# One scores step for both halves of the heads, softmax sums by products, normalization factors in the turn: two-layer transformer blocks and cross attention on eight cores

## The chip, the cores and the metric

The kernel runs on the 8 cores of one Trainium2 chip. Each core computes 8 of the 64 sequences, with no exchange between cores. The metric is the device time of one execution in microseconds (us), that of the slowest core. Engines are named as in the profile: PE (TensorE), DVE (VectorE), ACT (ScalarE), POOL (GpSimd), SP (SyncE, which issues most DMAs).

## What is computed

Per sequence of 128 tokens and 256 features: three attention layers with 8 heads of 32 features, then a cross attention with 16 heads of 16 features. Cut to what matters, one layer is

```python
scores = einsum('bhqd,bhkd->bhqk', q, k) / sqrt(dk)          # q and k by the same weights
sc = softmax(where(dam, scores, NEG)) * src_mask * dam
dist = sqrt(clip((sum(sc) - cumsum(sc)) * abs(i - j), 0))
te = clip(exp(-softplus(gamma) * dist), 1e-5, 1e5)
scores = softmax(where(dam & src_mask, scores * te, NEG))    # layer 2: first query's row is 0
x = layernorm(query + concat(scores @ v) @ oW.T + ob) * g1 + b1
x = layernorm(x + relu(x @ w1.T + c1) @ w2.T + c2) * g2 + b2  # layers 0 and 2 only
```

Layer 0 works on `ctx`, layer 1 on `x`, layer 2 takes queries and keys from layer 1 and values from layer 0. The cross attention takes its queries from layer 2, keys and values from `ctx`, has a padding mask and a last normalization.

## The kernel before, in words

A core treats its 8 sequences as 4 groups of 2 (256 tokens, `T`). Every engine has a written plan (`TENSOR_PLAN`, `SCALAR_PLAN`, `VECTOR_PLAN`, `POOL_PLAN`, `SYNC_PLAN`): a list of words `group.kind.arguments`, worked off in that order without any choice at run time, so a step that waits holds all that stands behind it on its engine. The four groups overlap in these plans. Semaphores carry the counts between engines; `Order` turns the lists into the numbers to wait for.

A layer *unit* `(l, pair)` holds the four heads of one half for both sequences: scores of 128x1024 in one of two PSUM buffers `scores_ps` (two banks each, by turns of the TensorE list). There are 24 layer units. Its steps:

- `scores` (PE, L852 to L885): four bf16 products lay the mask windows (L859), 16 fp32 products of 32 rows, 64 columns of weights and 128 moving columns add the scores (L873). An fp32 product is two records in the trace. Row half and PSUM bank go together, column half and sequence too (`quarters`).
- `max1` (DVE, L1224), `exp1` (ACT, L1085: eight activations with sums, one per head segment), `dist` (DVE, L1231 to L1236: reciprocal, scan of sums from the end), `x` (DVE, L1246: eight products by position and reciprocal), `ln`, `root`, `effect` (ACT, L1115 to L1125), `scores2` (DVE, L1259: times the scores; this frees the scores buffer), `select` (POOL, L1398), `max2` (DVE, L1267, L1268).
- `exp2` (ACT, L1085: eight activations with sums `z2`, in place in `X`), `pt` in two halves (PE, L897: three transposes each; copied to `probs_f` by ACT or DVE, L615).
- `recip` (DVE, L1273: 1 / `z2`), `widen` (POOL, L1415: spread over 32 columns a head), and in `att` (PE, `attend`) two transposes that turn this to features by queries (L915), then 16 products of 32 columns of values with 64 columns of probabilities (L919, L926). `spread` (ACT, L1137) copies the turned factors, `att` (DVE, L620) multiplies the two.

A cross unit `(3, sequence, half of features)` has eight heads. Its scores are four products of 64 rows with 512 columns (L883), against keys that `diag` (POOL or DVE, L675, four operations) has laid block by block in `xk_diag`, two slots; below them lie padding rows (L863). One `exp1` with sums makes the probabilities (L1085, `XX`); then come 8 transposes (L901), one transpose of factors (L931) and eight value products (L936). There are 16 cross units.

After the heads: `o` (PE, L947), `sums` (DVE: residual L1298, statistics L1305 and L1308, and a first pass (x - mean) x g, L1311), `dev` (POOL, L1425, L1427: the power -1/2), `tok` (DVE, L1325: times the deviation, plus b), `turn` (PE, four transposes L955, copied by ACT or DVE, L622), `up` and `half`/`down` (PE, L827, L997; hidden copied by ACT or DVE, L652, L654). There are 24 normalizations of two sequences each, four of them the last ones. `warm` steps are idle products that fill waits (L1005).

`exponentials_done`, `wait_turned` and `take` wait for exponentials, for a free buffer of `X` or `XX`, and for a filled PSUM bank of `gen_ps`. Where `tok` of a step is done, its consumers `turn` and the next `sums` follow.

Of the kernel before, what the change touches and what calls it, by code (L numbers as in the profile page):

```python
# [65 lines left out]
UNIT_KINDS = ("scores", "diag", "max1", "exp1", "dist", "x", "ln", "root", "effect", "scores2", "select", "max2", "exp2",  # L66
# [21 lines left out]
    0.k.0 0.warm.1.7 0.scores.0.1 0.scores.0.0 0.v.1 0.v.0 0.k.1 1.k.0 1.warm.1.3 0.vx 0.kx 0.scores.1.0 0.fold  # L88
    2.warm.1.4 0.scores.1.1 0.pt.0.1.0 0.pt.0.1.1 3.warm.0.13 0.pt.0.0.0 4.warm.0.3 0.pt.0.0.1 1.k.1 0.att.0.1
    0.att.0.0 1.v.0 1.scores.0.0 0.o.0 1.scores.0.1 0.pt.1.0.0 0.pt.1.0.1 6.warm.2.8 0.turn.0.1 7.warm.3.5 0.up.0.2  # L90
    0.pt.1.1.0 0.up.0.1 0.pt.1.1.1 0.up.0.0 0.att.1.0 0.up.0.3 0.att.1.1 1.scores.1.0 0.o.1 1.v.1 1.scores.1.1
    1.pt.0.0.0 0.half.0 0.turn.1.1 1.pt.0.0.1 0.down.0 1.pt.0.1.0 1.pt.0.1.1 0.k.2 1.att.0.1 1.att.0.0 1.kx
    0.scores.2.0 2.k.1 1.o.0 0.scores.2.1 1.pt.1.0.0 2.k.0 0.turn.0.2 1.pt.1.1.0 1.pt.1.0.1 0.v.2 1.turn.0.1 1.att.1.0
    1.pt.1.1.1 1.up.0.1 1.up.0.3 1.att.1.1 2.scores.1.1 1.up.0.2 1.up.0.0 0.pt.2.0.0 2.scores.1.0 0.pt.2.0.1 1.half.0
    0.pt.2.1.0 0.pt.2.1.1 2.v.0 0.att.2.0 0.att.2.1 2.v.1 0.o.2 1.down.0 1.o.1 2.scores.0.0 2.pt.1.1.0 0.turn.2.1
    2.pt.1.1.1 2.scores.0.1 0.up.2.0 0.up.2.1 0.up.2.2 0.up.2.3 0.half.2 2.pt.1.0.0 2.pt.1.0.1 0.down.2 1.turn.1.1
    3.k.1 1.turn.0.2 1.k.2 0.turn.2.2 2.att.1.1 0.q 2.att.1.0 0.scores.3.1.0 0.scores.3.1.1 2.pt.0.0.0 2.pt.0.1.0
    2.pt.0.0.1 2.o.1 2.pt.0.1.1 2.att.0.0 0.pt.3.1.0.0 0.pt.3.1.0.1 0.scores.3.0.0 2.att.0.1 0.pt.3.1.1.0 0.pt.3.1.1.1
    0.scores.3.0.1 2.o.0 0.att.3.1.0 1.scores.2.1 0.pt.3.0.0.0 0.att.3.1.1 0.pt.3.0.0.1 1.scores.2.0 2.turn.0.1
    2.turn.1.1 0.pt.3.0.1.0 1.v.2 2.up.0.2 2.up.0.1 0.pt.3.0.1.1 2.k.2 2.up.0.3 0.att.3.0.0 0.att.3.0.1 2.scores.2.0  # L100
    2.up.0.0 1.pt.2.1.0 3.scores.1.1 1.pt.2.1.1 2.half.0 2.down.0 1.pt.2.0.0 1.pt.2.0.1 1.att.2.1 1.vx 3.v.1 1.att.2.0
    2.scores.2.1 1.o.2 3.k.0 2.turn.0.2 3.scores.1.0 3.v.0 2.pt.2.0.0 1.turn.2.1 2.v.2 2.pt.2.0.1 3.pt.1.1.0 1.up.2.1
    1.up.2.0 3.pt.1.1.1 1.up.2.2 1.up.2.3 2.att.2.0 3.scores.0.1 1.half.2 2.pt.2.1.0 2.pt.2.1.1 1.down.2 3.scores.0.0
    2.att.2.1 3.att.1.1 3.pt.1.0.0 3.pt.1.0.1 2.o.2 1.turn.2.2 3.att.1.0 1.q 0.o.3 2.turn.2.1 3.o.1 2.up.2.0 2.up.2.3
    2.up.2.1 2.up.2.2 2.half.2 2.down.2 3.pt.0.1.0 3.turn.1.1 1.scores.3.0.1 3.pt.0.0.0 3.pt.0.0.1 3.pt.0.1.1 3.k.2
    1.scores.3.0.0 3.att.0.0 3.att.0.1 3.scores.2.0 3.o.0 1.pt.3.0.1.0 1.pt.3.0.1.1 2.kx 3.scores.2.1 2.turn.2.2
    3.turn.0.1 1.pt.3.0.0.0 1.pt.3.0.0.1 3.up.0.0 3.up.0.2 3.up.0.1 3.up.0.3 3.half.0 3.down.0 1.att.3.0.0
    1.scores.3.1.0 1.scores.3.1.1 1.att.3.0.1 3.pt.2.1.0 3.turn.0.2 2.q 3.v.2 3.pt.2.1.1 3.pt.2.0.0 3.pt.2.0.1
    2.scores.3.1.1 3.att.2.1 3.att.2.0 1.pt.3.1.0.0 1.pt.3.1.1.0 1.pt.3.1.1.1 1.pt.3.1.0.1 3.o.2 1.att.3.1.0
    2.scores.3.1.0 1.att.3.1.1 2.scores.3.0.0 2.pt.3.1.1.0 3.turn.2.1 2.pt.3.1.1.1 1.o.3 3.up.2.0 3.up.2.2 3.up.2.1  # L110
    3.up.2.3 3.half.2 3.down.2 2.pt.3.1.0.0 2.pt.3.1.0.1 2.vx 2.scores.3.0.1 2.att.3.1.1 3.turn.2.2 3.kx 3.q
    2.pt.3.0.0.0 2.att.3.1.0 3.scores.3.1.1 2.pt.3.0.0.1 2.pt.3.0.1.0 2.pt.3.0.1.1 3.scores.3.1.0 2.att.3.0.0
# [1387 lines left out]
```

## Time and profile before

| what | value |
|---|---|
| three runs | 408.41, 408.25, 385.48 us; median 408.25 |
| profiled execution | 386.0 us |
| its span on the slowest core | 384.3 us (cores: 380.9 to 384.3) |
| granted TensorE clock, mean of the cores | 0.984 to 0.989 |
| busy PE, DVE, ACT, POOL | 364.1, 341.9, 310.6, 107.5 us |

The span goes from the first to the last instruction. Busy time counts an engine once, however many of its instructions overlap; the records of matmuls overlap, so starts tell more than lengths. Idle time of an engine that is not the bottleneck costs nothing.

### The profile page before, as it was taken

The page shows a single profiled execution, that of the slowest core. Times are in us where ns is not written, and L with a number is a line of the kernel's source. Part 1 is how long each engine was busy: PE and PEld are TensorE (multiplying, and loading weights), DVE is VectorE, ACT ScalarE, POOL GpSimd, SP SyncE. Part 2 cuts the span into 40 slices and gives each one's busy share as a digit, 9 for nine tenths or more (in the row PEclk, how much of TensorE's full clock was granted, in tenths as well). Part 3 has the DMA queues.
Part 4 walks back from the last instruction along what each step waited for, and adds up shares of the span by engine and source line. Part 5 has one row for each costly group of instructions (what it writes and reads, how often), then busy time and mean ns, then how long its engine had stood idle before and what let it go on. Part 6 is the DMA issues. An engine that isn't in the chain of part 4 may idle for free.

```text
span 384.3 us, 10051 instructions; the slowest of 8 cores (380.9 to 384.3 us)
## 1 busy us (share of the span) xinstructions
PE 364.1 (95%) x3544; PEld 276.8 (72%) x3544; DVE 341.9 (89%) x888; ACT 310.6 (81%) x1269; POOL 107.5 (28%) x236
## 2 busy tenths in 40 slices
PE   8599799999999999999999999999999999999992
PEld 4476476787778778866778788788778866787561
DVE  3789989999999999999999999899999888717883
ACT  4179989899999969889999999967878798274780
POOL 4003031323422061343211352330623242103421
PEclk9799989999999999999999999999999999999999
DMA  2899961040000100000000200000000000000001
GB/s 69 180 230 204 333 214 37 3 96 3 2 3 3 53 17 29 1 3 2 3 2 3 84 1 2 2 4 2 0 29 3 0 2 2 2 1 2 1 29 55
DMA packets 7756, 16.36 MB, mean 43 GB/s; under 512 B 3138, under 2 KB 3710, under 8 KB 6940
## 3 DMA queue, kind: packets, MB, share of 16 engines
q1 hardware_dynamic: 7004, 15.10, 13.8%
q10 hardware_dynamic: 704, 0.64, 0.8%
q8 instruction: 28, 0.46, 0.5%
q14 instruction: 20, 0.16, 0.1%
HBM read 14.66 MB, written 1.07 MB: 41 GB/s over the span
## 4 chain that ended last, share of the span: by engine, by line
PE 48%; DVE 37%; ACT 7%; issue 4%; DMA 1%; POOL 1%; SPq 0%; DVEq 0%; POOLq 0%; ACTq 0%
PE gen_ps L827 12%; DVE X L1246 7%; PE gen_ps L997 6%; PE gen_ps L947 5%; DVE E L1233 4%; PE gen_ps L835 4%; PE gen_ps L901 3%; PE scores_ps L883 3%; ACT X L1085 3%; DVE tok L1325 3%; DVE X L1259 3%; PE scores_ps L873 3%; DVE nm L1224 2%; DVE res L1298 2%; ACT E L1085 2%
## 5 line engine op out<-in xcount | busy, mean ns | idle before, releaser
L1085 ACT ACTIVATE X<-X,nm 128x128 f32<-128x128 f32 x192 | 69.2, 371 | 7.9 <-DVE nm L1268 7.7
L1085 ACT ACTIVATE E<-scores_ps,nm 128x128 f32<-128x128 f32 x192 | 67.3, 377 | 9.2 <-DVE nm L1224 9.0
L1398 POOL TENSOR_TENSOR X<-X,later_keys 128x256 f32<-128x256 f32 x48 | 35.3, 757 | 106.0 <-DVE X L1259 106.0
L827 PE MATMUL gen_ps<-f_buf,up_w 128*128 128x256 f32 x256 | 58.5, 382 | 0.2 <-DVE f_buf L622 0.2
L997 PE MATMUL gen_ps<-down_w,hidden 128*128 128x256 f32 x256 | 57.9, 380 | 0.0
L1224 DVE TENSOR_REDUCE nm<-scores_ps 128x8 f32<-128x1024 f32 x40 | 48.4, 1213 | 5.5 <-PE scores_ps L873 3.9
L827 PEld LDWEIGHTS gen_ps<-f_buf,up_w 128*128 128x128 f32 x256 | 47.4, 190 | 7.9 <-issue 1.1
L997 PEld LDWEIGHTS gen_ps<-down_w,hidden 128*128 128x128 f32 x256 | 47.7, 190 | 6.9 <-DVE hidden L652 0.2
L1246 DVE SCALAR_TENSOR_TENSOR X<-E,rz,pos_f 128x128 f32<-128x128 f32 x192 | 47.2, 315 | 0.7
L1085 ACT ACTIVATE XX<-scores_ps,nm 128x128 f32<-128x128 f32 x128 | 45.1, 393 | 3.1 <-DVE nm L1224 2.1
L1085 ACT ACTIVATION_READ_ACCUMULATOR E<-scores_ps,nm 128x1 f32 x192 | 41.7, 217 | 0.0
L1233 DVE TENSOR_TENSOR_SCAN E<-chain,E 128x768 f32<-128x768 bf16 x24 | 40.9, 1704 | 0.0
L1085 ACT ACTIVATION_READ_ACCUMULATOR X<-X,nm 128x1 f32 x192 | 37.8, 197 | 0.0
L1415 POOL TENSOR_SCALAR rz_wide<-rz 128x128 f32<-128x128 f32 x40 | 13.7, 356 | 68.0 <-DVE rz L1273 64.8
L1085 ACT ACTIVATION_READ_ACCUMULATOR XX<-scores_ps,nm 128x1 f32 x128 | 29.7, 232 | 0.0
L873 PE MATMUL scores_ps<-k_f 32*64 32x128 f32 x768 | 28.2, 286 | 0.7 <-DVE k_f L634 0.7
L1115 ACT ACTIVATE X<-X,root_floor 128x768 f32<-128x768 f32 x24 | 22.9, 954 | 5.6 <-DVE X L1246 5.4
L873 PEld LDWEIGHTS scores_ps<-k_f 32*64 32x64 f32 x768 | 22.1, 139 | 6.4 <-issue 5.4
L615 ACT COPY probs_f<-gen_ps 128x384 f32<-128x384 f32 (+1 forms) x41 | 21.1, 529 | 5.5 <-PE gen_ps L901 3.5
L947 PE MATMUL gen_ps<-small_w,att_f 128*128 128x256 f32 x96 | 24.6, 386 | 0.9 <-issue 0.7
L1259 DVE SCALAR_TENSOR_TENSOR X<-X,scores_ps 128x512 f32<-128x512 f32 (+1 forms) x48 | 24.2, 546 | 0.9 <-ACT X L1125 0.9
L615 DVE COPY probs_f<-gen_ps 128x384 f32<-128x384 f32 (+1 forms) x39 | 23.4, 605 | 0.8 <-PE gen_ps L901 0.3
(141 smaller groups left out, 759.4 us busy)
## 6 DMA issues: line engine op xcount, KB each, us to landing
up_w<-in_up SPq DMA_DIRECT2D x2, 1024.0 KB, 11.1
down_w<-in_down SPq DMA_DIRECT2D x2, 1024.0 KB, 13.2
small_w<-in_small_w SPq DMA_DIRECT2D x3, 512.0 KB, 10.6
norms<-in_norms SPq DMA_DIRECT2D x1, 1536.0 KB, 12.0
small_w<-in_small_w SPq DMA_DIRECT2D x1, 1280.0 KB, 8.1
ctx_f<-in_ctx_f SPq DMA_DIRECT2D x4, 256.0 KB, 3.4
x_f<-in_x_f SPq DMA_DIRECT2D x4, 256.0 KB, 3.5
ctx_t<-in_ctx_t SPq DMA_DIRECT2D x4, 256.0 KB, 5.7
```

The costliest lines, as they stand in the source:

```text
L615: last = copy(probs_f[:, P_SLOT[g, u], half * n:(half + 1) * n], ps[:, 0:n])
L827: mm = nc.tensor.matmul(ps[:, i * T:(i + 1) * T], w[:, k, c * P:(c + 1) * P], src[:, k, :], start=(k == 0), stop=(k == C - 1))
L873: mm = nc.tensor.matmul(out[halves[b], bank * BANK + at:bank * BANK + at + S], k[head, c, first:first + HALF], k[head, c, b * S:(b + 1) * ...
L947: nc.tensor.matmul(out, att[:, c, b, :], w[:, c, :], start=(c == 0), stop=False)
L997: nc.tensor.matmul(out, hidden[:, f, b * S:(b + 1) * S], down_w[l][:, f, :], start=(f == 0), stop=False)
L1085: a = nc.scalar.activation(dst[:, to:to + n], src[:, at:at + n], ACT.Exp, bias=minus_max[:, h:h + 1], accum_out=sums[:, h:h + 1])
L1115: nc.scalar.activation(x, x, ACT.Ln, bias=root_floor[:, :]).then_inc(ln_done, 1)
L1224: nc.vector.tensor_reduce(nm1[:, UNIT[g, u], :], unit_heads(scores_ps[SLOT[g, u]][:, :]), AX_X, ALU.max, negate=True).then_inc(max1_done, 1)
L1233: nc.vector.tensor_tensor_scan(e, chain[FIRST_KEY_MASK[l]][:, ::-1], e, 0.0, ALU.mult, ALU.add).then_inc(scan_done, 1)
L1246: ins = nc.vector.scalar_tensor_tensor(out=X[:, p, first:first + n], in0=E[:, E_SLOT[g, u], first + 1:first + n + 1], scalar=rz1[:, UNIT[g ...
L1259: ins = nc.vector.scalar_tensor_tensor(out=part, in0=part, scalar=1e-5, in1=scored[:, :, early, 0:HALF if early else S], op0=ALU.max, op1= ...
L1398: ins = nc.gpsimd.tensor_tensor(part, part, later, ALU.add)
```

## The change

1. **Joint scores.** One `scores` step per layer (both pairs), and one per sequence in the cross attention (both halves). It waits until both scores buffers are free and fills both; unit p always lies in buffer p. The layer products run over sequence, then pair, then bank; the cross products are split to 32 rows and 256 columns, and `diag` makes two blocks instead of four (four slots).
2. **Exponentials of turned differences.** `exp2`, and `exp1` of the cross units, are gone. DVE subtracts the maximum (`sub`: two operations in place in `X`; `xsub`: two from PSUM to `XX`), PE turns the differences, and ACT takes the exponential as it copies the turned half to `probs_f`. All 80 of these evictions are on ACT.
3. **Sums by products with ones.** `recip`, `widen` and their transposes are gone. In `att`, 16 (layer) or 8 (cross) products with ones give the sums at the place of the factors; `spread` is a logarithm and an exponential of its negative, on ACT. In layer 2 the first query is set to 0 there.
4. **Normalization factors in the turn.** For all but the last normalizations the first pass of `sums` is gone; `tok` gives (x - mean) x deviation, 16 on ACT (with a `shift` made by POOL) and 4 on DVE; the turn's eviction multiplies by g and adds b, as two operations of 256 columns. For the residual POOL multiplies the tokens by g in place (`gain`, 16 steps, after the turn's transposes), and b is added to the rows that a product adds later. `norms` shrinks from 12 to 7 rows; two small loads bring the four b rows to `norm_rows`.
5. **Plans.** All five lists, the order of banks (`BANKS`) and `KEYS_PLAN` are written anew, with a new list `TOKENS_PLAN` for token buffers. Steps that move: `up` evictions on DVE 14 to 7 (ACT 18 to 25), `k` 5 to 3, `q` 3 to 1, `v` 1 to 0, `vx` 0 to 2. Idle products of the `warm` steps 43 to 66. In the first group layer 0 stands further ahead of layer 1 and of the next group. SP's list moves group 2's padding load ahead.

The `x` step (eight products by position and reciprocal) is as before.

```diff
@@ orders
-SLOT = {(g, step[1]): slot for (g, step), slot in scores_order.slots(2).items()}
+def both(u):
+    return ("scores", u[:-1])
+def slot_of(u):
+    return u[-1]
-DIAG_SLOTS = 2
+DIAG_SLOTS = 4
@@ read (evictions)
-                last = copy(probs_f[:, P_SLOT[g, u], half * n:(half + 1) * n], ps[:, 0:n])
+                dst = probs_f[:, P_SLOT[g, u], half * n:(half + 1) * n]
+                last = nc.scalar.activation(dst, ps[:, 0:n], ACT.Exp)
...
-                last = copy(turned(g, *step[1:]).rearrange("p c n -> p (c n)"), ps[:, :])
+                for c in range(C):
+                    src, dst = ps[:, c * T:(c + 1) * T], turned(g, *step[1:])[:, c, :]
+                    gain, bias = (norm_cols[:, i, n, c:c + 1] for i in range(2))
+                    if vector:
+                        last = nc.vector.tensor_scalar(dst, src, gain, bias, ALU.mult, ALU.add)
+                    else:
+                        last = nc.scalar.activation(dst, src, ACT.Identity, bias=bias, scale=gain)
@@ new, DVE
+        def minus_max(eng, ops, table, g, u):
+            eng.wait_ge(max2_done, max2_order.upto(g, ("max2", u)))
+            x, heads = X[:, X_SLOT[g, u], :], nm2[:, UNIT[g, u], :].rearrange("p (j e) -> p e j", e=2)
+            for early, (part, n) in enumerate(((late_part(x), S), (early_part(x), HALF))):
+                ins = ops.tensor_tensor(part, part, heads[:, early].unsqueeze(2).to_broadcast([P, 4, n]), ALU.add)
+            ins.then_inc(sub_done[table is POOL], 1)
...
+            def minus_max_cross(g, u):
+                wait_turned(dve, g, u)
+                dve.wait_ge(max1_done, max1_order.upto(g, ("max1", u)))
+                slot, half = slot_of(u), UW // 2
+                for i, done in enumerate((probs_half, scores_free[slot])):
...
+                    nc.vector.tensor_tensor(unit_heads(XX[:, X_SLOT[g, u], part]), unit_heads(scores_ps[slot][:, part]), heads,
+                                            ALU.add).then_inc(done, 1)
@@ scores
-                wait(pe, scores_free[p], bank_order[p].before(g, ("scores", u)))
+                for p in range(2):
+                    wait(pe, scores_free[p], scores_order.before(g, ("scores", u)))
...
-                            for bank, b in quarters:
-                                head = slice(bank * HALF + u[1] * DK, bank * HALF + (u[1] + 1) * DK)
...
+                            for b in range(2):
+                                for p in range(2):
+                                    for bank in range(2):
+                                        head = slice(bank * HALF + p * DK, bank * HALF + (p + 1) * DK)
+                                        first = b * S + (0 if early else HALF)
+                                        mm = nc.tensor.matmul(scores_ps[p][halves[b], bank * BANK + at:bank * BANK + at + S],
+                                                              k[head, c, first:first + HALF], k[head, c, b * S:(b + 1) * S],
+                                                              start=False, stop=(c == 1 and early == 1))
...
+                    for c in range(C):
+                        for half in range(2):
+                            for quarter in range(4):
+                                rows_ = slice(quarter * 32, (quarter + 1) * 32)
+                                at = (quarter % 2) * BANK + c * 2 * S
+                                queries = slice(u[1] * S + half * HALF, u[1] * S + (half + 1) * HALF)
+                                mm = nc.tensor.matmul(scores_ps[quarter // 2][halves[half], at:at + 2 * S],
+                                                      q_f[rows_, Q_SLOT[g], c, queries], xk_diag[rows_, DIAG_SLOT[g, u + (c,)], :],
+                                                      start=False, stop=(c == 1))
@@ attend
-                    for early in range(2):
-                        nc.tensor.transpose(spread_to[:, 1 - early], wide[:, early * P:(early + 1) * P], ident[:, :])
+                    for b in range(G):
+                        for early in range(2):
+                            for j in range(4):
+                                first = (j // 2) * C * (S + HALF) + (C * S if early else (j % 2) * S) + b * HALF
+                                column = z_ones[:, 1 + j % 2 if early else 0, :]
+                                nc.tensor.matmul(ps[j * DK:(j + 1) * DK, (G + b) * S + (1 - early) * HALF:(G + b + 1) * S - early * HALF],
+                                                 column, probs[:, first:first + HALF], start=True, stop=True)
@@ ScalarE
+            def act_tokens(g, l, which):
+                i = NORM_SLOT[g, l, which]
+                act.wait_ge(shift_done, shift_order.upto(g, ("dev", l, which)))
...
+                for b in range(G):
+                    a = nc.scalar.activation(norm_out(g, l, which)[:, b, :], res[:, i, b, :], ACT.Identity,
+                                             bias=shift[:, i, b:b + 1], scale=rstd[:, i, b:b + 1])
...
-                nc.scalar.copy(dst, ps[:, n:2 * n]).then_inc(spread_done, 1)
+                nc.scalar.activation(dst, ps[:, n:2 * n], ACT.Ln).then_inc(z_logs, 1)
+                act.wait_ge(z_logs, spread_order.upto(g, ("spread", u)))
+                if u[0] != 2:
+                    nc.scalar.activation(dst, dst, ACT.Exp, scale=-1.0).then_inc(spread_done, 1)
+                    return
...
@@ norm_sums, deviation and gain
+                    dve.wait_ge(gain_done, gain_order.upto(g, ("gain",) + ((l, 1) if which == 2 else (l - 1, 1 if l == 2 else 2))))
...
+                    for b in range(G):
+                        ins = nc.gpsimd.tensor_scalar(shift[:, i, b:b + 1], moments[:, i, b, 0:1], rstd[:, i, b:b + 1], -1.0,
+                                                      ALU.mult, ALU.mult)
...
+            def gain(g, l, which):
+                take(pool, g, ("turn", l, which))
+                tokens = norm_out(g, l, which)
+                nc.gpsimd.tensor_tensor(tokens, tokens, norm_g[:, norm_row(l, which), :].unsqueeze(1).to_broadcast([P, G, D]),
+                                        ALU.mult).then_inc(gain_done, 1)
```

## Rows read from the trace of the kernel before

**Rows 1.** Busy time by stage: stage, length, PE, PEld, DVE, ACT, POOL.
```profile
60.00:240.00 180.00, 176.35 (x1849) 139.26 (x1853) 178.68 (x464) 167.60 (x675) 54.74 (x106) 1.00 0.06 16
...
320.00:360.00 40.00, 40.00 (x333) 30.09 (x336) 25.73 (x68) 21.20 (x96) 8.61 (x23) 1.00 0.01 2
```

**Rows 2.** PE's timeline: one layer unit's scores, then one `att`.
```profile
99.68 0.41 PE L859 MATMUL scores_ps<-dam_bias,turned_bf 64*64 64x512 bf16 x4
100.02 1.10 PE L873 MATMUL scores_ps<-k_f 32*64 32x128 f32 x32
101.06 0.33 PE L897 MATMUL gen_ps<-ident,X 128*128 128x128 f32 x1
...
212.87 0.38 PE L915 MATMUL gen_ps<-ident,rz_wide 128*128 128x128 f32 x2
213.19 0.43 PE L919 MATMUL gen_ps<-probs_f,v_t 128*32 128x64 f32 x16
213.43 0.41 PE L926 MATMUL gen_ps<-probs_f,v_low 128*32 128x64 f32 x16
213.77 0.48 PE L835 MATMUL gen_ps<-small_w,ctx_f 128*128 128x256 f32 x1
```

**Rows 3.** PE's timeline in narrow windows: the first records of two scores steps.
```profile
218.56 0.34 PE L873 MATMUL scores_ps<-k_f 32*64 32x128 f32 x4
...
218.56 0.45 PE L873 MATMUL scores_ps<-k_f 32*64 32x128 f32 x8
...
348.81 0.60 PE L883 MATMUL scores_ps<-xk_diag,q_f 64*64 64x512 f32 x4
```

**Rows 4.** PE's timeline: one cross unit's scores, then one cross `att`.
```profile
348.57 0.41 PE L863 MATMUL scores_ps<-pad_bias,ones 64*64 64x512 bf16 x4
348.81 1.03 PE L883 MATMUL scores_ps<-xk_diag,q_f 64*64 64x512 f32 x8
349.77 0.33 PE L931 MATMUL gen_ps<-ident,rz_wide 128*128 128x128 f32 x1
350.03 0.64 PE L936 MATMUL gen_ps<-probs_f,xv_t 128*32 128x128 f32 x16
350.61 0.66 PE L955 MATMUL gen_ps<-ident,tok 128*128 128x128 f32 x4
```

**Rows 5.** Groups by line on DVE: count, busy and mean, idle before.
```profile
L1224 DVE TENSOR_REDUCE nm<-scores_ps 128x8 f32<-128x1024 f32 x40 | 48.4, 1213 | 5.5 <-PE scores_ps L873 3.9 <-PE scores_ps L883 1.6
...
L615 DVE COPY probs_f<-gen_ps 128x384 f32<-128x384 f32 (+1 forms) x39 | 23.4, 605 | 0.8 <-PE gen_ps L901 0.3 <-PE gen_ps L897 0.2
L1311 DVE SCALAR_TENSOR_TENSOR res<-res,moments,norms 128x256 f32<-128x256 f32 x48 | 20.8, 475 | 0.0
L1325 DVE SCALAR_TENSOR_TENSOR tok<-res,rstd,norms 128x256 f32<-128x256 f32 x40 | 19.0, 519 | 1.3 <-POOL rstd L1427 1.3
...
L1267 DVE TENSOR_REDUCE nm<-X 128x4 f32<-128x512 f32 x24 | 16.2, 676 | 1.2 <-POOL X L1398 1.0
...
L1268 DVE TENSOR_REDUCE nm<-X 128x4 f32<-128x256 f32 x24 | 9.8, 409 | 0.0
...
L641 DVE TENSOR_TENSOR xk_f<-gen_ps,pad_mask 128x512 f32<-128x512 f32 x4 | 2.8, 688 | 1.3 <-PE gen_ps L827 1.3
```

**Rows 6.** The chain that ended last: eight activations with sums of one unit.
```profile
119.90 2.77 ACT E L1085 x16
```

**Rows 7.** Timeline: the unit of rows 2 leaves its buffer, the next enters.
```profile
117.94 1.01 DVE L1259 SCALAR_TENSOR_TENSOR X<-X,scores_ps 128x512 f32<-128x512 f32 x2
...
119.77 0.41 PE L859 MATMUL scores_ps<-dam_bias,turned_bf 64*64 64x512 bf16 x4
```

**Rows 8.** Timeline: the first scores, the last scores, the last normalization's pass.
```profile
12.98 0.41 PE L859 MATMUL scores_ps<-dam_bias,turned_bf 64*64 64x512 bf16 x4 [4.09 <-DMA dam_bias<-dam_rows]
...
366.07 1.03 PE L883 MATMUL scores_ps<-xk_diag,q_f 64*64 64x512 f32 x8
...
380.92 0.88 DVE L1325 SCALAR_TENSOR_TENSOR out_t<-res,rstd,norms 128x256 f32<-128x256 f32 x2 [0.65 <-DVE res L1311]
```

More of the change, by code:

```diff
@@ L87 @@
 TENSOR_PLAN = """
[L88 to L112, printed above, removed]
@@ L328 @@
 Q_SLOT = {g: slot for (g, step), slot in Order(TENSOR, "q").slots(Q_SLOTS).items()}
+gain_order = Order(POOL, "gain")
+shift_order = Order(POOL, "dev", chosen=lambda g, step: (g, ("tok",) + step[1:]) in Order(SCALAR, "tok").index)
+scaled_order = Order(VECTOR, "sums", chosen=lambda g, step: step[1] == L)
+tok_order = {by_act: Order(SCALAR if by_act else VECTOR, "tok") for by_act in (True, False)}
 out_order = Order(VECTOR, "tok", chosen=lambda g, step: step[1] == L)
@@ L605, in read @@
                 wait_loaded(eng, g, "pad_mask")
-            if kind in ("k", "up") and once(("cols", vector)):
+            if kind in ("k", "up", "turn") and once(("cols", vector)):
                 eng.wait_ge(dve_ready, 1)
@@ L671, in diag_blocks @@
             if last is not None:
-                eng.wait_ge(scores_done, scores_order.upto(last[0], ("scores", last[1][1])))
+                eng.wait_ge(scores_done, scores_order.upto(last[0], both(last[1][1])))
             read_out(eng, g, ("kx",))
-            for j in range(4):
+            for j in range(2):
                 ins = ops.tensor_scalar(xk_diag[:, slot, j * S:(j + 1) * S], xk_f[:, XK_SLOT[g], u[2], b * S:(b + 1) * S],
@@ L770, in setup @@
                 sp.dma_start(rows[:, :], t["rows"]).then_inc(rows_in, 16)
+                for first, n in ((0, 3), (4, 1)):
+                    sp.dma_start(norm_rows[first:first + n, :], t["norms"][NORMS + 1 + first:NORMS + 1 + first + n]
+                                 ).then_inc(rows_in, 16)
                 for bank in range(2):
@@ L1370, in _ @@
             nc.gpsimd.memset(half_shift[HALF:P, 1:2], float(-HALF))
-            for first in (0, HALF):
-                link(nc.gpsimd.memset(keep_row[first:first + 1, :], 0.0))
+            for half in range(2):
+                nc.gpsimd.memset(z_ones[half * HALF:(half + 1) * HALF, 1 + half, :], 1.0)
             for first in (0, HALF):
```

512 lines of the change are left out of this document (269 added, 243 removed).

## The prediction

> **What bounds the kernel now.** I read the stages first [rows 1]. From 60 to 240 us TensorE is busy 176.4 of 180 us and VectorE 178.7 of 180; ScalarE, at 167.6, is the only one with some air. From 320 to 360 us TensorE is busy all 40 us while VectorE (25.7) and ScalarE (21.2) idle a third to a half of the time. So two engines are full through the layers and one alone near the end. A busy TensorE need not be a working one, so I read its list next, by start-to-start times: in [rows 2] one step begins where the one before ends, with no idle noted on any line, and the steps are as long as their columns. It works, and is not merely occupied. The third view is that of the costliest groups on VectorE and ScalarE [rows 5, 6], the fourth the life of one scores buffer [rows 7]. The reader is to see that a gain must come off TensorE's list, and that relief of the other two counts only where TensorE waits for them.
>
> The sums are made against the profiled execution: span 384.3, time 386.0, so 1.7 lie outside the span. It stands 22.25 under the median of the three runs (408.25) and 0.5 over the lowest (385.48); what I forecast is a time of this same kind.
>
> **TensorE, term by term.** (a) *Layer scores.* Now one unit (bias windows, then 32 records) takes 101.06 - 99.68 = 1.38 us, 0.34 of it the biases [rows 2]. Four records start together and the next four follow 0.11 later (four span 0.34, eight 0.45) [rows 3]: four tiles of the array run side by side, and the pace is their columns. The joint step issues 64 records in an order (row groups innermost, then the other column half) that gives eight different tiles in a row, on four different banks. If eight run side by side: 64 / 8 x 0.11 = 0.88, the tail of now (1.04 - 8 x 0.11 = 0.16), biases 0.34 + 0.21 for the second four = 0.55; together 1.59 for two units against 2.76. That is -1.17 x 12 = -14.0.
> (b) *Cross scores.* Now 349.77 - 348.57 = 1.20 per unit, 0.24 biases and 0.96 scores [rows 4]; four of the eight records span 0.60 and eight 1.03 [rows 3, 4], so 0.43 for four and 0.86 for the unit are columns, 0.10 is the rest. The four products of a unit have 64 rows and 512 columns; afterwards they have 32 rows and 256 columns, twice as many per pair of units, again eight tiles: the column time of a pair falls from 2 x 0.86 to 0.86. Two units: 0.55 + 0.86 + 0.10 = 1.51 against 2.40, -0.89 x 8 = -7.1.
> (c) *Sums by products with ones.* In `attend` 16 matmuls (32 records, 64 columns) replace two transposes. Two groups of 16 such records take 213.77 - 213.19 = 0.58; the transposes take 213.19 - 212.87 = 0.32 [rows 2]. +0.26 x 24 = +6.2. In a cross unit 8 matmuls like the value products (350.61 - 350.03 = 0.58) replace one transpose (350.03 - 349.77 = 0.26) [rows 4]: +0.32 x 16 = +5.1.
> Sum of TensorE: -14.0 - 7.1 + 6.2 + 5.1 = -9.8. The bound: that eight tiles run together no row of before shows. At four, a layer pair takes 0.55 + 1.76 + 0.16 = 2.47 (-0.29 x 12 = -3.5) and a cross pair 0.55 + 1.72 + 0.10 = 2.37 (-0.2 in all), and the sum is +7.6. I take eight, since the four that run now run without a loss. 23 more idle matmuls (66 for 43) stand in waits that the written order expects; with no wait there they would cost at most about 23 x 0.24 = +5.5 (the 0.24 is that of four in [rows 4]).
>
> By the Trainium skill ("TensorE: Matmul & The Clock Gate", the section "Wait — 56ns, not 53.3ns?") starts never come closer than about 25 ns however few the columns. Rows differ: 16 records start within 213.43 - 213.19 = 0.24, 15 ns each [rows 2]. By the rule (a) would be 0.55 + 64 x 0.025 = 2.15 (-7.3), (c) 0.80 - 0.32 (+11.5), (b) and the cross sums as above, together +2.2: an estimate from that page under which the kernel would stay at about 386.
>
> **VectorE.** Gone: 39 copies of probabilities 23.4; the first pass of 40 of 48 normalizations, 20.8 x 40/48 = 17.3; 32 of 40 token passes, 19.0 x 32/40 = 15.2 [rows 5]; small ones (reciprocals, seven `up` steps, key blocks at two instead of four operations), which I put at 15 in all, an estimate from the rows of like width. Added: 24 subtractions in layers. No such operation on two SBUF operands of 128x512 and 128x256 is in the trace; by the reductions over the same tiles 0.68 + 0.41 = 1.09, as low as 0.8 and as high as 1.4 beside GpSimd: +26 (19 to 34). 32 subtractions out of PSUM at 0.69, the row of the 128x512 product [rows 5]: +22. Net about -23 of 342.
> **ScalarE.** Gone: 24 second exponentials and 16 cross ones at up to 2.77 for eight [rows 6]: at most -111. Added: 39 evictions at 0.6, VectorE's price for them: +23 [rows 5]; logarithm and exponential for each spread, tokens (16 steps of two), two-part turns: 35 to 50, at 0.4 to 0.5 for an operation of 256 columns. Net -38 to -53. ScalarE stops mattering as a total. It matters as a queue: every eviction of probabilities now stands in it, and a spread waits there for its own logarithm.
>
> **What this is worth.** In the full stretch TensorE had 180 - 176.4 = 3.6 us of idle; with VectorE 7% lighter I take back 2 of them. Each normalization loses its first pass (beside GpSimd's power, so no gain on the path) and gains GpSimd's shift, two tiny operations that I take at 0.6; the turn becomes two operations (+0.3); the path through the second softmax loses 2.77 - 1.09 = 1.7. They lie beside TensorE's other groups and I cost them at nothing; uncovered, 20 turns would cost 20 x (0.6 + 0.3) = 18. Moved evictions count here too: GpSimd's new gain waits for the turn's matmul, and the selections behind it in its queue wait with it (then the maxima, then the transposes); SyncE's two small row loads stand ahead of layer 2's windows, which are wanted much later; the norms load shrinks and nothing waits for it. The start (first scores at 12.98, released by a DMA [rows 8]) keeps its release; depth-first order there may win a little: -2. At the end, the last joint step hands VectorE two maxima and four subtractions (2 x 1.21 + 4 x 0.69 = 5.2) before the last transposes, where now the last unit alone needs 1.21 + 2.77 = 4.0: +1.2. Sum: 386.0 - 9.8 - 2 - 2 + 1.2 = 373.4; I say **374**.
>
> **Rivals.**
> *VectorE was the real bound.* Then its 23 come off, 363. For: 178.7 of 180. Against: TensorE's unbroken list.
> *Nothing but TensorE's sum, and part of that is eaten* by the gain and shift waits and the fuller ScalarE queue: about 381. For: every other engine's relief is off the path by [rows 1] near the end.
> *Small matmuls do not overlap further* (four tiles, or a floor per start): TensorE +7.6, less the 4 of start and relief, plus the 1.2 of the end: 391. Against: [rows 2, 3].
> *The joint step is a barrier.* Both buffers must be free before TensorE may start it, and all its later steps queue behind. A buffer now lives from 99.68 to 118.95, 19.3 us [rows 2, 7]; in a pair the second unit's exponentials come 2.77 behind, so 22.0. Twelve layer pairs: 264; eight cross pairs at 1.5 + 2.4 + 2.8 = 6.7: 54; before the first scores 13, after the last 384 - 367 = 17 [rows 8]: 348. What is left is the refill, now 119.77 - 118.95 = 0.8 at the unit shown [rows 7]. With 20 refills the barrier sets the end from (384 - 348) / 20 = 1.8 us each; if one half of a `down` or a row of evictions stands in front and makes it 2.6, the time is 348 + 52 + 1.7 = 402, slower. Against: 19.3 is mostly queueing behind ScalarE and VectorE, both of which get lighter.
> *It doesn't do what it says:* the turns' cover fails (+18, so 374 + 18 = 392); I count this in with the barrier.
>
> **Chances.** Forecast (365 to 379): 0.42; VectorE 0.15; only TensorE, part eaten 0.17; no further overlap 0.10; barrier 0.16. A difference under 2% (7.7 us) can hardly be told from no change. Under 378.3: 0.39 + 0.15 + 0.02 = 0.56; within 2%: 0.03 + 0.15 + 0.08 + 0.02 = 0.28; slower than 393.7: 0.16. The range that leaves out 2 in 10 runs from 359 to 394; the forecast's own is 365 to 379.
>
> **What would show it.** Right: a joint layer step of about 1.6 us with eight score records in 0.11; a cross one of 1.5; VectorE near 320 and ScalarE near 260 in total; TensorE still without idle from 60 to the end. Wrong: records four by four; TensorE idle in front of the bias windows, released by VectorE's second product or by a cross subtraction (barrier); idle in front of the transposes or `up`, released by ScalarE (evictions queue); VectorE at its limit with TensorE idle (subtractions dearer than 1.4).

## The result, and the profile after

The changed kernel takes 400.2 us in the profiled execution and 399.7 in another, the kernel before 385.5 to 385.8 beside them: 1.037 times as long [1.034, 1.040]. It became slower; forecast were 374 and a range up to 394. (All times here are of executions in which both dies ran alike; in others, of either kernel, one die ran at a lower clock.) The profiled span is 398.2 us.

First the page: busy time, then TensorE's busy share and its granted clock in tenths, in 40 slices of 10 us.

```profile
PE 362.9 (91%) x4655; PEld 282.5 (71%) x4655; DVE 330.7 (83%) x800; ACT 263.7 (66%) x781; POOL 111.5 (28%) x199
...
PE   8698999999889889999999999699868999999992
...
PEclk9699999999999989999999999989996999999998
```

ScalarE lost 47 us, as forecast (38 to 53); VectorE 11 by this row, 19 by the sum of its groups (376.5 to 357.4), not 23. TensorE is as busy as before in a span 14 us longer. The slices with 6, 8 and 6 in the right half of its row (249 to 299 us) are where to look, and its clock falls behind them. The stages [rows 1], with 240 to 320 us between; columns as there, granted clock behind POOL. The first row is the middle stage of the kernel before, the others are of the changed kernel.

```profile
240.00:320.00 80.00, 79.46 (x752) 62.62 (x741) 73.51 (x191) 65.46 (x272) 24.86 (x53) 1.00 0.02 5
...
60.00:240.00 180.00, 171.28 (x2426) 139.58 (x2426) 169.41 (x409) 147.80 (x456) 53.82 (x84) 0.99 0.05 15
240.00:320.00 80.00, 69.81 (x819) 56.76 (x818) 61.93 (x146) 52.17 (x146) 29.04 (x44) 0.94 0.01 2
320.00:360.00 40.00, 39.97 (x446) 32.37 (x445) 28.27 (x67) 12.69 (x30) 7.94 (x14) 1.00 0.04 15
```

From 60 to 240 us TensorE was idle 3.6 us and is idle 8.7; from 240 to 320 it was idle 0.5 and is idle 10.2. VectorE, at 178.7 of 180 before, has air now: it is not what fills the time.

Was TensorE's sum wrong? PE's timeline of a joint layer step, the same with the window cut at two places, and of a cross step; they answer to [rows 2 to 4].

```profile
244.84 0.63 PE L904 MATMUL scores_ps<-dam_bias,turned_bf 64*64 64x512 bf16 x8
245.40 1.21 PE L920 MATMUL scores_ps<-k_f 32*64 32x128 f32 x64
246.53 0.70 PE L1056 MATMUL gen_ps<-down_w,hidden 128*128 128x256 f32 x2
...
245.40 0.44 PE L920 MATMUL scores_ps<-k_f 32*64 32x128 f32 x11
...
245.40 0.55 PE L920 MATMUL scores_ps<-k_f 32*64 32x128 f32 x19
...
371.92 0.63 PE L908 MATMUL scores_ps<-pad_bias,ones 64*64 64x512 bf16 x8
372.48 1.12 PE L935 MATMUL scores_ps<-xk_diag,q_f 32*64 32x256 f32 x32
373.53 1.13 PE L1006 MATMUL gen_ps<-small_w,xatt_f 128*128 128x256 f32 x4
```

A layer pair takes 246.53 - 244.84 = 1.69 (forecast 1.59), a cross pair 1.61 (1.51), and eight more records end 0.11 later: eight tiles run side by side. In totals by line, from the groups of PE:

```profile
L969 PE MATMUL gen_ps<-probs_f,z_ones 128*32 128x64 f32 x768 | 16.1, 225 | 0.3 <-issue 0.2
L920 PE MATMUL scores_ps<-k_f 32*64 32x128 f32 x768 | 16.1, 302 | 0.0
L989 PE MATMUL gen_ps<-probs_f,pair_ones 128*32 128x128 f32 x256 | 10.2, 277 | 0.2 <-ACT probs_f L641 0.2
L935 PE MATMUL scores_ps<-xk_diag,q_f 32*64 32x256 f32 x256 | 9.5, 388 | 0.0
L904 PE MATMUL scores_ps<-dam_bias,turned_bf 64*64 64x512 bf16 x96 | 8.0, 408 | 6.5 <-DMA dam_bias<-dam_rows 4.6 <-DVE X L1336 1.6 <-issue 0.3
```

Layer scores with biases fell from 28.2 + 10.1 to 16.1 + 8.0 us (-14.2; forecast -14.0), cross scores with theirs from 16.6 + 6.6 to 9.5 + 5.0 (-8.7; -7.1); the sums take 16.1 + 10.2 where transposes took 9.9 + 4.7 (+11.7; +11.3). In all -11.2, a little better than the forecast's -9.8. The last row says too that TensorE waited 1.6 us in all for a scores buffer before the twelve joint steps.

So the time went into waits. The two that belong together, ScalarE's and TensorE's, from the list of waits (total, times, longest):

```profile
ACT tok L1185 <- DVE moments L1383: 14.9, 4, 6.3
...
PE gen_ps L1014 <- ACT tok L1185: 12.2, 5, 4.9
```

TensorE's transposes of tokens (the turn) wait for ScalarE's tokens, and ScalarE for statistics of VectorE. (For `shift` ScalarE waits as well, 11.6 us in seven places, but three of the five waits of TensorE make up 11.1 of the 12.2, and there the statistics end ScalarE's wait.) The longest of them on the timeline:

```profile
291.16 0.70 POOL L1496 TENSOR_TENSOR rstd<-rstd,neg_half 128x2 f32<-128x2 f32 x1
...
291.95 0.82 POOL L1500 TENSOR_SCALAR shift<-moments,rstd 128x1 f32<-128x1 f32 x2
...
294.53 0.60 PE L953 MATMUL gen_ps<-ident,XX 128*128 128x128 f32 x4
...
295.24 1.92 DVE L1312 SCALAR_TENSOR_TENSOR X<-E,rz,pos_f 128x128 f32<-128x128 f32 x8
297.08 0.75 DVE L1373 TENSOR_TENSOR res<-gen_ps,tok 128x256 f32<-128x256 f32 x2
297.75 0.74 DVE L1380 BATCH_NORM_STATS2 stats<-res 128x6 f32<-128x256 f32 x2
298.41 0.30 DVE L1383 BATCH_NORM_AGGREGATE moments<-stats 128x2 f32<-128x6 f32 x2
...
298.80 1.09 ACT L1185 ACTIVATE tok<-res,shift,rstd 128x256 f32<-128x256 f32 x2 [6.29 <-DVE moments L1383]
...
300.04 1.09 PE L1014 MATMUL gen_ps<-ident,tok 128*128 128x128 f32 x4 [4.91 <-ACT tok L1185]
```

The tokens that start at 298.80 are `3.tok.0.1`. Their own deviation was ready at 291.86 and their shift at 292.77. What they wait for is another sum, `2.sums.2.2`, whose statistics start at 298.41:

```python
reader = replaced_token_reader(g, (l, which))
if reader is not None:
    act.wait_ge(moments_done, 2 * sums_order.upto(*reader))
```

All first normalizations of layers 0 and 2 share one token buffer (`TOKEN_SLOTS[0, 1]` is 1). Its old tokens are the residual of a second normalization; until that sum has read them, ScalarE may not write. Before, the tokens were made on VectorE, behind that sum in the same list: the order was kept without a wait, and no queue of another engine stood still. The same wait precedes TensorE's idles of 3.03 at 137.9 us and 3.20 at 255.2; together 11.1 us. The clock behind them is 0.91 (140 to 160), 0.95 and 0.96 (240 to 280) and 0.85 (300 to 320), where it was 1.00 before; the four transposes of the last row take 1.09 instead of 0.6.

### The profile page after: what moved, and what is told of

Its sections match the earlier page's. It is cut to its first block, busy times and chain, and to the rows that moved or that the text cites. A ratio compares the mean times of both kernels' runs of the same rounds, so it can differ in the third digit from the quotient of the medians.

```text
span 398.2 us, 11604 instructions; the slowest of 8 cores (392.0 to 398.2 us)
## 1 busy us (share of the span) xinstructions
PE 362.9 (91%) x4655; PEld 282.5 (71%) x4655; DVE 330.7 (83%) x800; ACT 263.7 (66%) x781; POOL 111.5 (28%) x199
## 3 DMA queue, kind: packets, MB, share of 16 engines
q1 hardware_dynamic: 7012, 14.45, 11.7%
HBM read 14.02 MB, written 1.07 MB: 38 GB/s over the span
## 4 chain that ended last, share of the span: by engine, by line
PE 59%; DVE 25%; issue 5%; ACT 5%; DMA 3%; POOL 2%; POOLq 0%; DVEq 0%; ACTq 0%
PE gen_ps L871 13%; PE gen_ps L1056 12%; DVE X L1312 6%; PE gen_ps L1006 6%; PE gen_ps L879 4%; PE gen_ps L953 3%; PE gen_ps L949 3%; DVE E L1299 3%; PE scores_ps L920 3%; PE gen_ps L969 2%; PE gen_ps L1014 2%; DVE X L1336 2%; PE scores_ps L935 2%; DVE X L703 2%; PE gen_ps L989 2%
## 5 line engine op out<-in xcount | busy, mean ns | idle before, releaser
L641 ACT ACTIVATE probs_f<-gen_ps 128x384 f32<-128x384 f32 (+1 forms) x80 | 40.6, 546 | 39.3 <-PE gen_ps L953 28.6
L1494 POOL TENSOR_TENSOR rstd<-moments,eps_col 128x2 f32<-128x2 f32 x24 | 8.6, 357 | 152.1 <-DVE moments L1383 151.8
L1144 ACT ACTIVATION_READ_ACCUMULATOR E<-scores_ps,nm 128x1 f32 x192 | 45.4, 237 | 0.0
L1185 ACT ACTIVATE tok<-res,shift,rstd 128x256 f32<-128x256 f32 x32 | 17.5, 598 | 26.6 <-DVE moments L1383 14.9
L703 DVE TENSOR_TENSOR X<-X,nm 128x512 f32<-128x512 f32 (+1 forms) x48 | 30.3, 675 | 0.2
L1373 DVE TENSOR_TENSOR res<-gen_ps,tok 128x256 f32<-128x256 f32 x32 | 12.0, 418 | 21.0 <-issue 12.0
L687 ACT ACTIVATE hidden<-gen_ps,cols 128x256 f32<-128x256 f32 x50 | 20.1, 472 | 13.5 <-PE gen_ps L871 13.4
L949 PE MATMUL gen_ps<-ident,X 128*128 128x128 f32 x144 | 21.3, 277 | 3.7 <-DVE X L703 3.4
L1014 PE MATMUL gen_ps<-ident,tok 128*128 128x128 f32 x80 | 13.3, 292 | 12.2 <-ACT tok L1185 12.2
L1511 POOL TENSOR_TENSOR tok<-tok,norms 128x512 f32<-128x512 f32 x16 | 22.2, 1389 | 7.9 <-PE gen_ps L1014 7.9
## 6 DMA issues: line engine op xcount, KB each, us to landing
down_w<-in_down SPq DMA_DIRECT2D x2, 1024.0 KB, 12.3
small_w<-in_small_w SPq DMA_DIRECT2D x3, 512.0 KB, 12.8
```

Source lines behind the costliest of these rows:

```text
L641: last = nc.scalar.activation(dst, ps[:, 0:n], ACT.Exp)
L703: ins = ops.tensor_tensor(part, part, heads[:, early].unsqueeze(2).to_broadcast([P, 4, n]), ALU.add)
L949: mm = nc.tensor.transpose(ps[:, i * S:(i + 1) * S], X[:, X_SLOT[g, u], first:first + S], ident[:, :])
L1144: a = nc.scalar.activation(dst[:, to:to + S], src[:, at:at + S], ACT.Exp, bias=minus_max[:, h:h + 1], accum_out=sums[:, h:h + 1])
```

## The experiments

**Two token buffers (e1).** In the changed kernel:

```diff
-TOKEN_SLOTS = {(0, 1): 1, (1, 1): 2, (2, 2): 2, (0, 2): 2}
+TOKEN_SLOTS = {(0, 1): 2, (1, 1): 2, (2, 2): 2, (0, 2): 2}
```

> The changed kernel with two buffers instead of one for the tokens of the first normalizations of layers 0 and 2; nothing else differs. Theory A (token buffer): the three long idles of TensorE before a turn (3.03 at 137.9, 3.20 at 255.2, 4.91 at 295.1 us) end with ScalarE's tokens, and ScalarE waited there for the statistics of the sum that still reads the only buffer. With a second buffer they go: 400.2 less some 10 of idle and less up to 7 of lost clock (the granted clock is 0.91, 0.95, 0.96, 0.98 and 0.85 in the slices behind them), so 383 to 391. Theory B (joint scores as a barrier): nothing changes, 398 to 401. Theory C (the longer path of a normalization, shift on GpSimd, tokens on ScalarE, turn in two parts, is late by itself): at most 2 us less, 398 to 400.

384.4 us, 0.9963 [0.9942, 0.9983] of the kernel before: 15.5 less than the change. PE's timeline at the turn that waited 4.91, then two stages with the clock:

```profile
287.20 0.60 PE L953 MATMUL gen_ps<-ident,XX 128*128 128x128 f32 x4
287.63 0.60 PE L1014 MATMUL gen_ps<-ident,tok 128*128 128x128 f32 x4
```

```profile
60.00:240.00 180.00, 173.54 (x2442) 141.40 (x2443) 173.69 (x421) 150.95 (x461) 55.12 (x86) 1.00 0.05 15
240.00:320.00 80.00, 77.27 (x972) 62.80 (x972) 71.58 (x160) 54.07 (x154) 32.36 (x48) 1.00 0.02 5
```

The turn follows at once, TensorE is busy 7.5 us more in the second stage, the clock is 1.00. Theory A holds. The joint step is the same here, so theory B can't explain the loss, nor can C: the longer path of a normalization is still there, and what is left of idle before turns is 0.8, 0.6 and 0.5 us.

**The same in the kernel before (e10), a control.** The same edit.

> The kernel before, with two token buffers as well; nothing else differs. A control: there the tokens are made on VectorE, behind the sums that read the old ones in the same list, and TensorE waits for no token over 0.6 us from 60 us on. Theory A (the single buffer costs only where ScalarE makes the tokens): no difference, 385.0 to 386.5. If it is a general gain of a second buffer: 380 or less.

385.4 to 386.1 us: no difference. Here the one buffer costs only where another engine writes it.

**Idle products in front of the three turns (e2).** In the changed kernel, one buffer:

```diff
-0.turn.2.1 ... 2.turn.2.1 ... 3.turn.0.1
+9.warm.2.12 0.turn.2.1 ... 10.warm.0.13 2.turn.2.1 ... 11.warm.2.20 3.turn.0.1
```

> The changed kernel with 12, 13 and 20 idle products right before the three turns that TensorE waits for, into the bank that the turn takes next. If the low clock behind the idles (0.91 at 140 to 160, 0.95 and 0.96 at 240 to 280, 0.85 at 300 to 320) follows from the idles themselves, the clock there is 1.00 and the time falls by 5 to 7, less what the products overrun: 393 to 396. If the clock falls for another reason (the records of eight tiles, or the die): 400 to 401.

394.1 and 394.5: 5.6 less, though ScalarE's waits for the statistics are still there (14.4 us of 14.9). Its stages:

```profile
140.00:160.00 20.00, 19.68 (x164) 16.39 (x163) 15.72 (x40) 16.37 (x53) 4.45 (x7) 1.00 0.01 2
...
300.00:320.00 20.00, 20.00 (x195) 16.85 (x194) 16.44 (x35) 10.44 (x22) 6.75 (x8) 1.00 0.01 2
```

So of the 15.5 some 10 are the idle itself and 5.6 the clock lost behind it. The Trainium skill ("TensorE: Matmul & The Clock Gate", section "HAM oscillation — how this bites in real kernels") says that a wait long enough for TensorE's clock to be lowered is paid a second time, as half-clock work after it; the clocks above and these 5.6 us agree.

**The joint step half after half (e4, and e5 with two token buffers).** The loop over the two buffers goes outside, so that the wait, the windows and the products of one come before those of the other (the cross step likewise):

```diff
                 for p in range(2):
                     wait(pe, scores_free[p], scores_order.before(g, ("scores", u)))
...
-                for p in range(2):
                     for bank, place in quarters:
...
-                                for p in range(2):
                                     for bank in range(2):
```

> The changed kernel with the joint scores step issued half after half: the wait for one buffer, its windows, its products, then the wait for the other buffer, its windows and its products. Four tiles instead of eight run side by side. If eight tiles ran at the pace of columns, a layer pair takes 2.4 to 2.5 instead of 1.7 and a cross pair 2.3 instead of 1.5: 12 x 0.75 + 8 x 0.8 = 15 us more of TensorE. If TensorE's list sets the end all along: 410 to 416. If the waits for other engines set it in part: 402 to 410. Theory B (the wait for both buffers is what was lost): the first half may start earlier, 394 to 399.

> The kernel with two token buffers, with the joint scores step issued half after half (four tiles instead of eight). On the changed kernel itself this cost 18.7 for some 15 of TensorE's columns. Theory T: the same 15 to 19 more, 399 to 404. Theory V: the layers' 9 are taken up in part, 392 to 398.

418.6 and 400.8 us: 18.6 and 16.4 more. A layer pair takes 2.74 in e5 instead of 1.69:

```profile
249.17 0.41 PE L903 MATMUL scores_ps<-dam_bias,turned_bf 64*64 64x512 bf16 x4
249.51 1.10 PE L918 MATMUL scores_ps<-k_f 32*64 32x128 f32 x32
250.54 0.41 PE L903 MATMUL scores_ps<-dam_bias,turned_bf 64*64 64x512 bf16 x4
250.88 1.10 PE L918 MATMUL scores_ps<-k_f 32*64 32x128 f32 x32
251.91 3.72 PE L1054 MATMUL gen_ps<-down_w,hidden 128*128 128x256 f32 x16
```

The barrier theory (B) falls a second time: the first half may start earlier, and all is slower.

**What holds the kernel at 384.4, 10 over the forecast?** Each product of ones issued twice (e7):

```diff
-for b in range(G):
+for b in (0, 1, 0, 1):
...
-for e in range(2):
+for e in (0, 1, 0, 1):
```

> The kernel with two token buffers, with each product of ones issued twice (16 more per attend of a layer, 8 more per attend of the cross attention). TensorE gets 24 times 0.45 to 0.58 and 16 times 0.55 more: 20 to 23 us. Theory T: 403 to 408. Theory V: in the layers it goes into TensorE's idle and beside VectorE, and only the cross units near the end pay, 8 to 13 more: 392 to 398.

403.3 (one execution, so without an interval): 18.9 more, as theory T (TensorE's list sets the time) has it and theory V (VectorE sets it through the layers: 392 to 398) does not. Of the 18.9, 6.6 come before the seventh joint layer step (131.9 us from the first to the seventh, 125.3 in e1). Then work taken from the others, always with two token buffers. Without the subtraction of maxima in the layers (e6), without the maxima as well (e11): the exponential is taken of zero times its argument, so the weights are equal. Without the third activation of a layer unit (e9), without maxima and that activation (e12).

```diff
-    ins = ops.tensor_tensor(part, part, heads[:, early].unsqueeze(2).to_broadcast([P, 4, n]), ALU.add)
...
-    nc.vector.tensor_reduce(heads[:, 0], late_part(x), AX_X, ALU.max, negate=True)
-    nc.vector.tensor_reduce(heads[:, 1], early_part(x), AX_X, ALU.max, negate=True).then_inc(max2_done, 1)
...
-    nc.scalar.activation(x, x, ACT.Exp, scale=-1.0).then_inc(te_done, 1)
```

> The kernel with two token buffers, without the 48 subtractions of the layers' maxima (the exponentials of the layers are taken of zero times the difference, so the weights of the values come out equal; the work is otherwise the same). VectorE loses 30 us. It tells what still holds the time at 384.5, 10.5 over the forecast. Theory V (through the layers VectorE sets the pace, so TensorE's saved columns turn into idle and idle products): 15 to 28 less, 357 to 370. Theory T (TensorE's list sets it, with what it waits in front of the transposes): 3.5 of idle after the subtractions go at most, 380 to 384. Between: both in turn, 370 to 380.

> The kernel with two token buffers, without the third activation of each layer unit on ScalarE (the exponential of the negative root, 0.84 us on 128x768; the scores are multiplied by the root instead). It stands in the chain that releases a scores buffer, on an engine that is busy 69%. Six layer pairs follow each other from 14 to 139 us, and each joint step starts 0.05 to 1.0 us after the last release. Theory R (in that stretch the round of the two buffers sets the pace, so TensorE's saved columns become idle there): 6 rounds shorten by 0.84 to 1.7 each, and the time by 5 to 11: 373 to 379. Theory V (VectorE, busy 98% in that stretch): 0 to 2 less, 382 to 384. Theory T (TensorE's list all along): 0 to 2 less.

> The kernel with two token buffers, without the layers' second maxima and without their subtraction (exponentials of zero times the scores): VectorE loses 30 + 26 = 56 us, 2.3 per unit. Without the subtraction alone (30 us) it gained 4.8, of which 3.2 by the seventh joint step. Theory V (VectorE, 98% busy from 36 to 120 us, sets the pace there): the seventh joint step comes another 5 or more earlier and the time falls to 370 to 375. Theory T (TensorE's list sets it): another 0 to 3, 376 to 380.

> The same without the third activation of each layer unit on ScalarE as well, so both the busiest engine and the chain that releases a scores buffer are lighter. Theory R+V (the round of the two scores buffers, made of VectorE's and ScalarE's steps together, holds the first 140 us): the seventh joint step, 139.4 with two token buffers, comes 8 to 15 earlier and the time is 362 to 372. Theory T: no more than 1 below the run without maxima.

The first scores start when a DMA lands, from 9.9 to 14.0 us on the cores of one execution of e1; so the table also has the way from the first joint layer step to the seventh, which is free of that. What is taken off is the sum of the groups.

| kernel | us | ratio to before | first step | seventh step | way between |
|---|---|---|---|---|---|
| before | 385.5 to 385.8 | 1 | 12.98 | 139.49 | 126.51 |
| e1 | 384.4 | 0.9963 [0.9942, 0.9983] | 14.04 | 139.37 | 125.33 |
| e6: 30 us off VectorE | 379.8 | 0.9851 [0.9834, 0.9869] | 13.58 | 136.13 | 122.55 |
| e9 (on core 1): 20 us off ScalarE | 383.8 | none (one run of before, 384.15) | 12.41 | 137.68 | 125.27 |
| e11: 56 us off VectorE | 378.3 | 0.9806 [0.9789, 0.9823] | 14.00 | 135.06 | 121.06 |
| e12: both | 378.0 | 0.9799 [0.9781, 0.9816] | 13.23 | 134.28 | 121.05 |

Seventy-odd us less of other engines' work are worth 6.4. The activation taken off ScalarE gives nothing on the way to the seventh step, neither alone (e9) nor beside the maxima (e12); the 4.3 us gained there come from VectorE. Theories V and R (the round of the two scores buffers sets the pace) fall where they were put to the test (e9, e11, e12). Theory T has its forecasts right there, and nearly so in e6 (379.8, where it had 380 to 384); that TensorE's list sets the pace in the first 140 us too is not shown by that, as the next runs say.

**Fewer idle products (e3, e13, e14).** Without the last four groups of the start, 27 of 79 (66 in `warm` steps and 13 ahead of them): in the changed kernel (e3), in e12 (e13), in e1 (e14).

```diff
-5.warm.0.3 6.warm.0.6 7.warm.2.8 8.warm.0.10
```

> The changed kernel without the last four groups of idle products of the start (3, 6, 8 and 10: 27 of 66). If these stand in waits (theory: costed at nothing), the time stays within 1.5 of 400, or rises where the clock falls in the gaps. If they stand in front of work, each costs its 0.24: 27 x 0.24 = 6.5 less, 393 to 395.

> The run without maxima and without the third activation (377.9), also without the last four groups of idle products of the start (27 of 79 in all). With the other engines lighter TensorE is idle 15.1 us only, 5.9 of them before the first scores. If the 27 idle products stand in its path there, 27 x 0.21 to 0.24 = 5.7 to 6.5 less: 371 to 373. If a wait that nothing shows takes their place: 376 to 378.

> The kernel with two token buffers, without the same 27 idle products. On the changed kernel this gave nothing (399.6 against 400.0). If VectorE holds the first 140 us, again within 1 of 384.5; if the idle products are in TensorE's path, 378 to 380.

399.7 (400.0 with them), 379.3 (378.0) and 383.8 (384.4). They stand in waits: in e14 TensorE's busy time up to 140 us falls by 6.0, and the way to the seventh step grows from 125.3 to 126.3. Part of that is the clock, 0.91 from 40 to 60 us where it was 1.00. But on three cores of e14 on which it stayed at 1.00 the way is 124.0 to 124.9, against 124.4 and 124.8 on the two such cores of e1: nothing is gained there either. In e13 other waits come in their place, 2.5 and 2.6 us for evictions of probabilities and 1.9 in front of an output product:

```profile
PE gen_ps L866 <- ACT probs_f L640: 2.6, 1, 2.6
PE gen_ps L964 <- ACT probs_f L640: 2.5, 1, 2.5
PE gen_ps L1001 <- issue: 1.9, 1, 1.9
```

**A scan beside GpSimd (e15).** In e1 three of the 24 deviations come late, as their first addition, 128x2, takes 1.62 us instead of 0.19. Three neighbours exchanged in VectorE's list, so that no scan follows those statistics:

```diff
-1.sums.0.1 0.dist.2.1 1.kx
+1.sums.0.1 1.kx 0.dist.2.1
...
-1.sums.2.2 3.dist.0.0 ... 3.dup.0
+1.sums.2.2 3.dup.0 3.dist.0.0 ...
...
-2.diag.3.1.1 3.sums.0.1 3.dist.2.0
+3.sums.0.1 2.diag.3.1.1 3.dist.2.0
```

> The kernel with two token buffers, with three neighbours exchanged in VectorE's list, so that no scan follows the statistics of three sums (a key block, early values or the padded keys come in between). In these three places GpSimd's addition of 128x2 took 1.62 to 1.64 us instead of 0.19, and ended with VectorE's scan of 1.71 us that began beside it. If the scan holds GpSimd, the three additions take 0.2 to 0.6, the idles of 0.82 and 0.54 before two turns go, and the time falls by 0.5 to 1.5: 383.0 to 384.0. If GpSimd is slow there for another reason, they stay at 1.6 and the time at 384.5.

385.0, 0.9987 [0.9978, 0.9996]: no gain over e1. The three additions take 0.19 to 0.20, as expected. But now `shift` (1.51 and 1.53 for two, 0.50 in most other places), or in the third place the power (2.28 instead of 0.70), stands beside the scan. Counted from the end of the statistics, `shift` ends 0.9 and 0.7 sooner in two places and 0.2 later in the third. TensorE's idle of 0.82 is gone; the one of 0.54, which VectorE's `att` ends, has grown to 1.15. The last section has rows.

## Why the prediction was wrong

1. *TensorE's terms* (a) -14.0, (b) -7.1, (c) +11.3 held: -14.2, -8.7, +11.7 by groups. (Start to start, as they were forecast, the pairs shown give 12 x -1.07 = -12.8 and 8 x -0.79 = -6.3, and the sums 0.47 and 0.46 where the transposes took 0.32 and 0.26, +6.8: -12.3 in all.) By an estimate from the Trainium skill ("TensorE: Matmul & The Clock Gate", section "Wait — 56ns, not 53.3ns?"), with starts no closer than about 25 ns, the 64 records of a joint step would have taken 1.60 us; they took 1.13, 18 ns each, and the measurement decides. The end's +1.2 held as well: from the last step of scores to the end 19.6 us (378.60 to 398.2) for 18.5.
2. *ScalarE* (-38 to -53) held: -47. *VectorE* by groups -19 instead of -23: a unit's two subtractions take 1.26, not 1.09, within the bound of 1.4.
3. *"They lie beside TensorE's other groups and I cost them at nothing"* is the step that failed, by 15.5 us. Its price for the failure (18, that is 392 for the whole) was near for the wrong reason: not twenty turns late by 0.9 each, but three by 3 to 5, and the clock behind them. Shift, tokens on ScalarE and the turn in two parts are covered nearly everywhere. What was missed is the wait that the move to ScalarE needs, for the reader of the only buffer (shown: e1, e10). The prediction named GpSimd's wait for the turn and SyncE's loads, and not this one.
4. *"With VectorE 7% lighter I take back 2 of them" and the start's -2* failed too, and e1 stays 10 us over 374. The first scores start at 13.78 instead of 12.98 [rows 8], within what cores differ by (10.2 to 13.0 before), so nothing was won there; and the first 140 us hardly moved. The seventh joint layer step, in the kernel before (its first half), in e1 and in e12:

```profile
139.49 0.41 PE L859 MATMUL scores_ps<-dam_bias,turned_bf 64*64 64x512 bf16 x4
```

```profile
139.37 0.63 PE L904 MATMUL scores_ps<-dam_bias,turned_bf 64*64 64x512 bf16 x8
```

```profile
134.28 0.63 PE L899 MATMUL scores_ps<-dam_bias,turned_bf 64*64 64x512 bf16 x8
```

   The idle products, all of which stand before 140 us, in the kernel before and in e1:

```profile
L1005 PE MATMUL gen_ps<-idle 128*64 128x512 bf16 x56 | 14.9, 411 | 1.0 <-POOL idle L1357 1.0
```

```profile
L1064 PE MATMUL gen_ps<-idle 128*64 128x512 bf16 x79 | 22.3, 434 | 1.0 <-POOL idle L1441 1.0
```

   Up to 140 us TensorE is busy 127.7 us in e1 and was busy 128.8. Without the idle products it did 8.5 us less of real work in e1 than before, and the idle products rose from 14.9 to 22.3 us: 7.4 of those 8.5. A busy slice was no working slice there, against the prediction's "it works, and is not merely occupied", which it had read at 99 to 101 and 213 us only. From 140 us to TensorE's last product the real work fell by 5.8 (235.3 to 229.5), and idle rose from 2.4 to 7.0, in a dozen waits of up to 1.2 us. What sets the pace of the first 140 us is not settled: relief of VectorE by 56 us shortens the way from the first step to the seventh by 4.3, relief of ScalarE by nothing, fewer idle products by nothing; but more real products lengthen it (e7, by 6.6, with the clock at 0.91 from 40 to 60 us; on the six cores where it stayed at 1.00 there, by 4 to 5). A chain through several engines for one group, with too little else ready beside it, would do so; no run shows it by itself.
5. *23 more idle matmuls at nothing*: held as a price (e3, e13, e14), though they mark where the gain went.
6. *The rivals.* The barrier's 402 is nearest by number, but its mechanism isn't there: the joint layer steps waited 1.6 us in all, and it decides only from 1.8 each. "VectorE was the real bound" fell with e6 and e11, four tiles with the first records. "It doesn't do what it says", counted in with the barrier, came nearest in kind, and deserved its own chance and the question which wait would take the cover away. One of the prediction's signs of being wrong did come, idle before transposes that ScalarE releases, but by its tokens and not by its evictions.

## What to carry to other kernels

When a step moves to another engine, list every buffer that it writes, and ask who still reads the old content: an order that one queue kept for nothing becomes a wait, and it stops all that stands behind it. A second buffer can be worth more than the whole change (here 15.5 us for one number in the code). And before you count columns off the busiest engine, split its busy time into work and filler, stage by stage: where filler stands, columns saved may become more filler.

## What was unexpected of the hardware

An addition of 128x2 on GpSimd takes 0.19 us, but 1.62 where VectorE's scan over 128x768 began just before it, and ends with the scan. GpSimd and VectorE in e1:

```profile
101.86 1.62 POOL L1494 TENSOR_TENSOR rstd<-moments,eps_col 128x2 f32<-128x2 f32 x1 [6.48 <-DVE moments L1383]
103.56 0.70 POOL L1496 TENSOR_TENSOR rstd<-rstd,neg_half 128x2 f32<-128x2 f32 x1
...
101.78 1.71 DVE L1299 TENSOR_TENSOR_SCAN E<-chain,E 128x768 f32<-128x768 bf16 x1
```

and in e15, where the scan starts 0.5 later:

```profile
101.78 0.19 POOL L1494 TENSOR_TENSOR rstd<-moments,eps_col 128x2 f32<-128x2 f32 x1 [6.60 <-DVE moments L1383]
102.05 0.70 POOL L1496 TENSOR_TENSOR rstd<-rstd,neg_half 128x2 f32<-128x2 f32 x1
102.85 1.51 POOL L1500 TENSOR_SCALAR shift<-moments,rstd 128x1 f32<-128x1 f32 x2
...
102.31 1.71 DVE L1299 TENSOR_TENSOR_SCAN E<-chain,E 128x768 f32<-128x768 bf16 x1
```

In the traces of before, e1 and e15, from 30 us on, each GpSimd instruction that began during a scan ended with it or later, whatever its size. It goes the other way too: where GpSimd's `gain` began 0.05 before a scan (226.64 in e1), the scan took 2.82 instead of 1.71. The Trainium skill ("GPSIMD Engine Reference", section "1. Specifications") says that the two share their SBUF interfaces and contend when VectorE's instruction has two inputs in SBUF; the scan has two, and the rows agree. The kernel before had its first pass (0.87 for two) between statistics and scan, and its addition never took more than 0.36: a removed operation can uncover such a neighbour.
